# Attention stages: the last subtraction of the 8-bit rounding moved to the vector engine, key transposes moved ahead of the output projection

### What is the reference?

```python
ln_out = _ln(hidden_states, ln_w, ln_b)
q = _ln(_fp8_linear_pertensor(ln_out, wq, wq_scale, q_in_scale).reshape(b, s, g, hpg, d), qln_w, qln_b)
k = _ln(_fp8_linear_pertensor(ln_out, wk, wk_scale, k_in_scale).reshape(b, s, g, d), kln_w, kln_b)
v = _fp8_linear_pertensor(ln_out, wv, wv_scale, v_in_scale).reshape(b, s, g, d)
core = _gqa(q, k, v).reshape(b, s, nh * d)          # softmax(q k^T / sqrt(d)) v
...                                                  # xout: the same with keys and values of the context
cat = jnp.concatenate([core, xout], axis=-1)
catq = _div_clamp_fp8(cat, proj_smooth)              # clip to +-448, round to an 8-bit float
return jnp.einsum('bsi,oi->bso', catq, wproj) * (proj_in_scale * proj_w_scale)
```

### What was edited?

GpSimd no longer makes the subtraction `cat = tb - mb`; VectorE makes it, in its own step behind the key's normalisation `kn`. VectorE's order within a step is also changed: the three first parts of the rounding run together and then the three Newton parts of the inverse root, where they alternated before; the query's normalisation `qn` comes ahead of the maxima, and the key's behind them. On TensorE the two key transposes move from behind the projection to ahead of it.

```diff
@@ -1206,11 +1206,7 @@
                         lower_part(nc.gpsimd, aw, work, chunks, i, N_CHUNKS + i, aw["lower_pool"])
 
                 def step(i, o):
-                    u, soft, out8 = units(i, o, 0, 1, 3)
-                    if out8.live:
-                        pool.wait_ge(cadd_ready, out8.count(1, 1))
-                        wait_unit(pool, pj_done, out8.before(2))
-                        nc.gpsimd.tensor_tensor(cat[out8.o % 2][:], tb[:], mb[:], ALU.subtract).then_inc(cat_ready, 1)
+                    u, soft = units(i, o, 0, 1)
                     if soft.live:
                         pool.wait_ge(rsum_ready, soft.count(1, 1))
                         pool.wait_ge(exp_ready, soft.count(4, 4))
@@ -1228,7 +1224,7 @@
                     if own_kv and u.live and o in CrossHead.WITH_UNITS:
                         cross_head_pool(pool, nc, aw, work, minus_mean[:], i, o)
 
-                pipeline(pool, step, ROUNDS, WIDTH, 3, peel_last=True)
+                pipeline(pool, step, ROUNDS, WIDTH, 1, peel_last=True)
 
             @block.vector
             def _(dve):
@@ -1290,14 +1286,17 @@
                             catc.settle()
                             nc.vector.tensor_tensor(tb[:], yb[:], mb[:], ALU.add).then_inc(cadd_ready, 1)
 
-                    def normalised():
+                    def normalised_query():
                         dve.wait_ge(r_ready, u.count(1, 1))
-                        wait_unit(dve, t_done, u.before(1))
+                        wait_unit(dve, tq_done, u.before(1))
                         nc.vector.tensor_tensor(qn[:].rearrange("p (h d) -> p h d", d=D),
                                                 q_bank(u).rearrange("p (h d) -> p h d", d=D),
                                                 r6[:, 0:HU].unsqueeze(2).broadcast_to([P, HU, D]), ALU.mult
                                                 ).then_inc(qn_ready, 1)
+
+                    def normalised_key():
                         dve.wait_ge(v_ready, u.count(1, 1))
+                        wait_unit(dve, t_done, u.before(1))
                         nc.vector.tensor_tensor(kn[:].rearrange("p (h d) -> p h d", d=D),
                                                 kv_bank(u)[:, 0:KW].rearrange("p (h d) -> p h d", d=D),
                                                 r6[:, HU:HU + GU].unsqueeze(2).broadcast_to([P, GU, D]), ALU.mult
@@ -1305,11 +1304,9 @@
 
                     if u.live:
                         norm_guess()
-                    for part in range(3):
-                        if f8.live:
+                    if f8.live:
+                        for part in range(3):
                             round8(part)
-                        if u.live:
-                            newton(part)
                     if pj.live and pj.o % UT == UT - 1:
 
                         dve.wait_ge(pj_done, pj.count(1, 1))
@@ -1320,12 +1317,21 @@
                             dve.wait_ge(x_added, tile_of(i, o, 4) + 1)
                             nc.vector.bn_stats(k["stat6"][:, bass.ds(tile_of(i, o, 4), 1), :].rearrange(
                                 "p a c -> p (a c)"), xt)
+                    if u.live:
+                        for part in range(3):
+                            newton(part)
                     if f8.live:
                         round8(3)
+                    if u.live:
+                        normalised_query()
                     if sm.live:
                         maxima()
                     if u.live:
-                        normalised()
+                        normalised_key()
+                    if f8.live:
+                        dve.wait_ge(cadd_ready, f8.count(1, 1))
+                        wait_unit(dve, pj_done, f8.before(2))
+                        nc.vector.tensor_tensor(cat[f8.o % 2][:], tb[:], mb[:], ALU.subtract).then_inc(cat_ready, 1)
                     if pv.live:
                         dve.wait_ge(pv_done, pv.count(1, 1))
                         wait_unit(dve, cadd_ready, pv.before(1))
@@ -1448,6 +1454,12 @@
                             qcols = qT_ps[:].rearrange("p (g b h s) -> p g b h s", g=GU, b=2, h=HPG)[:, g, :, h, :]
                             last = nc.tensor.transpose(qcols, qn[:, a * P:(a + 1) * P], ident[:])
                         last.then_inc(tq_done, 1)
+                        pe.wait_ge(kn_ready, t.count(1, 1))
+                        wait_unit(pe, kT_ready, t.before(1))
+                        wait_unit(pe, exp_ready, t.before(1, 4))
+                        for a in range(GU):
+                            last = nc.tensor.transpose(kT_ps[:, a * P:(a + 1) * P], kn[:, a * P:(a + 1) * P], ident[:])
+                        last.then_inc(t_done, 1)
                     if pj.live:
                         gpj = pj.o % UT
                         if not own_kv and pj.static and pj.n == 0:
@@ -1463,13 +1475,6 @@
                                                         start=(gpj == 0 and a == 0 and part == 0),
                                                         stop=(gpj == UT - 1 and a == HU - 1 and part == 1))
                         last.then_inc(pj_done, 1)
-                    if t.live:
-                        pe.wait_ge(kn_ready, t.count(1, 1))
-                        wait_unit(pe, kT_ready, t.before(1))
-                        wait_unit(pe, exp_ready, t.before(1, 4))
-                        for a in range(GU):
-                            last = nc.tensor.transpose(kT_ps[:, a * P:(a + 1) * P], kn[:, a * P:(a + 1) * P], ident[:])
-                        last.then_inc(t_done, 1)
                     if u.live:
                         gp, tp = u.o % UT, (u.o // UT) % 2
                         if gp == 0:
```

### What did one profiled run look like?

How to read it: one execution, slowest core, us unless ns; L and a number is a source line. 1 busy time by engine, 2 the same in 40 slices (tenths; PEclk the granted TensorE clock), 3 DMA queues, 4 the chain that set the end, 5 groups by cost and what they waited for, 6 DMA issues and landing times. The chain is left out here.

```text
span 1182.6 us, 23732 instructions
## 1 busy us (share of the span) xinstructions
PE 897.4 (76%) x6878; PEld 793.9 (67%) x6878; DVE 909.8 (77%) x2442; ACT 727.6 (62%) x2471; POOL 391.3 (33%) x498
## 2 busy tenths in 40 slices
PE   3720066423999999999998469999999999997638
PEld 2610033213888888888888458888888888887627
DVE  7989989887888888888888447777777777776471
ACT  3454044374878878877887357777777777774313
POOL 0009900000334444444443443343333433333124
PEclk9865589756999999999999569999999999998559
DMA  6022100002000000000000120000000000000400
GB/s 217 1 108 71 36 1 0 0 0 107 2 2 0 0 0 0 0 0 0 0 0 1 46 79 6 6 6 9 4 4 4 9 4 4 0 0 1 147 19 18
DMA packets 18265, 26.95 MB, mean 23 GB/s; under 512 B 1264, under 2 KB 15408, under 8 KB 17456
## 3 DMA queue, kind: packets, MB, share of 16 engines
q1 hardware_dynamic: 17840, 25.41, 6.3%
q0 software_dynamic: 384, 1.05, 0.3%
HBM read 23.83 MB, written 2.62 MB: 22 GB/s over the span
## 5 line engine op out<-in xcount | busy, mean ns | idle before, releaser
L1213 POOL TENSOR_TENSOR c_cat<-c_tb,c_mb 128x512 fp32r<-128x512 bf16 x64 | 74.3, 1161 | 143.8 <-DVE c_tb L1291 143.8
L1213 POOL TENSOR_TENSOR s_cat<-s_tb,s_mb 128x512 fp32r<-128x512 bf16 x64 | 74.1, 1158 | 112.8 <-DVE s_tb L1291 112.8
L1386 ACT ACTIVATE c_p<-c_kT_sc_ps,c_nmax 128x64 f32<-128x64 f32 x256 | 76.7, 312 | 53.5 <-DVE c_nmax L1257 53.5
L1403 PE MATMUL s_qo_ps<-wq,s_xqf 128*128 128x512 f32 x256 | 76.0, 419 | 32.5 <-POOL s_xqf L1195 32.5
L1386 ACT ACTIVATE s_p<-s_kT_sc_ps,s_nmax 128x64 f32<-128x64 f32 x256 | 76.7, 312 | 26.8 <-DVE s_nmax L1257 23.8
L1403 PE MATMUL c_qo_ps<-wq,c_xqf 128*128 128x512 f32 x256 | 77.0, 423 | 17.2 <-DVE wv L645 17.1
L1461 PE MATMUL s_pj_ps<-wp,s_cat 128*128 128x256 f32 x512 | 79.6, 300 | 1.5 <-POOL s_cat L1213 1.5
L1461 PE MATMUL c_pj_ps<-wp,c_cat 128*128 128x256 f32 x512 | 79.0, 298 | 1.5 <-POOL c_cat L1213 1.5
L1218 POOL TENSOR_TENSOR c_pn<-c_p,c_rsum 128x256 f32<-128x256 f32 x64 | 39.2, 613 | 115.0 <-DVE c_rsum L1340 115.0
L1218 POOL TENSOR_TENSOR s_pn<-s_p,s_rsum 128x256 f32<-128x256 f32 x64 | 39.2, 613 | 112.0 <-DVE s_rsum L1340 112.0
L1333 DVE TENSOR_TENSOR c_yb<-c_qo_ps,c_ism 128x512 bf16<-128x512 f32 x64 | 44.3, 692 | 37.8 <-PE c_qo_ps L1438 37.8
(11 more groups left out here) (359 smaller groups left out, 2899.4 us busy)
## 6 DMA issues: line engine op xcount, KB each, us to landing
x_res<-in_x SPq DMA_DIRECT2D x4, 512.0 KB, 6.0
vT<-in_ctxT SPq DMA_DIRECT2D x2, 1024.0 KB, 10.8
tf_work<-in_wqT SPq DMA_DIRECT2D x2, 1024.0 KB, 5.9
tf_work<-in_wprojT SPq DMA_DIRECT2D x2, 1024.0 KB, 5.5
w_work<-in_wqxT SPq DMA_DIRECT2D x2, 1024.0 KB, 6.5
w_work<-in_wkvxT SPq DMA_DIRECT2D x2, 1024.0 KB, 8.2
c_ctx<-in_ctxT SPq DMA_DIRECT2D x16, 128.0 KB, 2.2
w_work<-in_wprojT SPq DMA_DIRECT2D x2, 1024.0 KB, 7.3
```

The lines of the kernel that those rows point to most:

```text
L1213: nc.gpsimd.tensor_tensor(cat[out8.o % 2][:], tb[:], mb[:], ALU.subtract).then_inc(cat_ready, 1)
L1386: nc.scalar.activation(pe_s[:, a * S:(a + 1) * S], sc_ps[:, a * S:(a + 1) * S], ACT.Exp, bias=nmax[:, a:a + 1], accum_out=psum_s[:, a:a + ...
L1403: last = nc.tensor.matmul(out_ap, x_col(h), w_pair[part][:, h, c0:c1], start=(n == 0), stop=(n == 2 * KC - 1))
```

### How long did it take before?

| What | Value |
|---|---|
| time before, median of 3 runs | 1182.81 us (1182.74 to 1183.97) |
| time of the profiled execution | 1184.29 us |
| span of its profile | 1182.6 us |
| mean granted TensorE clock | 0.881 of full speed |
| busy: PE, DVE | 897.4 us (76%), 909.8 us (77%) |
| busy: ACT, POOL | 727.6 us (62%), 391.3 us (33%) |
| self stage, 334.5 to 500 us: PE, DVE, ACT, POOL busy | 155.78, 134.47, 132.61, 68.15 us of 165.5 |
| cross stage, 740 to 900 us: PE, DVE, ACT, POOL busy | 155.43, 126.55, 115.40, 57.55 us of 160 |
| granted TensorE clock in these two stretches | 1.00 and 1.00 |

### Did it help?

The edit hardly moved the run time (-0.43%).

The changed kernel takes 1175.98 us (median of 8 runs, 1174.14 to 1178.36) where the kernel before, timed beside it, takes 1181.3 us (median of 8, 1178.16 to 1183.97). The ratio is 0.9957, with a 95% interval of 0.9943 to 0.997: 0.43% faster, a third of what was forecast.

A forecast was written before the change was run, and what follows sets the result against it. TensorE's idle time before the value product bounded the gain at 33 us. Half was expected, 10 us in self and 5 us in cross: 1182.8 - 15 = 1168 us, range 1155 to 1188 us.

The forecast's parts named there:

- The ceiling: Both stages: TensorE's idle time before the value product, 64 x 0.33 + 64 x 0.18 = 33 us, is the most to gain.
- The cross stage, where TensorE's step leaves the others room: Cross stage: half of its share of TensorE's idle time is gained, 64 x 0.08 = 5 us.
- VectorE occupies about 5.5 us afterwards: Self step: VectorE's occupancy rises from 4.73 to about 5.5 us, below the 5.77 us step, as tight as TensorE's 5.44 us.
- The lost interleave: VectorE's step: undoing the interleave adds about 0.3 us, as each rounding and Newton part waits for the one before.
- Half of the ceiling, 10 us, in self: Self stage: half of TensorE's idle time before the value product is gained, 64 x 0.16 = 10 us.
- strongest way to the slower side: Self: maxima, exponentials, key square and next sum close a 5.9 us ring; 8 us more, cross unchanged, 1191 us; slower 0.22.

### Why was the prediction wrong?

The direction was right and the size was not: 15 us were forecast, and 5.3 us were measured (1181.3 to 1175.98 us, ratio 0.9957).

**The main cause.** In the profiled executions, one of each kernel, the first 60 steps between evacuations (the instruction in which VectorE reads the value product out, once per step) took, in self, 344.91 us instead of 346.27 us, and in cross 363.55 us instead of 361.78 us: together nothing. In cross, one part of the change took back what another gave. VectorE's new order made the exponentials end later, and the key transposes, moved ahead of the projection on TensorE, may not start before the exponentials end. So TensorE's weight loads stood 0.22 us a cross step (5.6 us in 25) in front of them and its multiplications 0.11 us (2.7 us in 25), with the ready projection behind. With the key transposes alone put back behind the projection the kernel took 1167.2 us, 8.8 us less than the changed kernel's 1175.98 us, and the cross step fell from 6.083 to 5.923 us. With the maxima alone put back ahead of the query's normalisation that wait disappeared too, and the kernel took 1169.81 us. Put together from its parts, the change reads: the kernel before 1181.3 us (1179.97 us beside the next run), with VectorE's new order alone 1171.59 us, with the subtraction on VectorE as well 1167.2 us (a step within the noise of the two ratios), and with the key transposes moved ahead as well 1175.98 us.

In self another ring closed: VectorE's reduction, its chain up to the maxima, the exponentials, the key's square and the next reduction. One round takes 5.76 us in the changed kernel, which is the step.

**The ceiling: it held.** The prediction took TensorE's idle time in front of the value product, 33 us in all, as the most to be had. That wait did vanish in both stages, from 8.7 and 4.5 us in the two stretches of 150 us to 0.0 and 0.1 us, and the best kernel measured took 1167.2 us against the 1180.3 us of the kernel before beside it, 13 us less.

**"The cross stage, where TensorE's step leaves the others room": wrong, and this was the step that failed most.** The prediction saw that the key transposes would wait for the exponentials, and gave it no price where TensorE is the fuller engine (145.55 of 150 us busy in cross before, against 140.16 us in self). But what stands behind a wait in an in-order stream waits with it, and here that was the ready projection. Instead of 5 us less, the first 60 cross steps took 1.8 us more (363.55 instead of 361.78 us). With the transposes put back they took 354.26 us, 7.5 us less than before: without this wait the forecast for cross would have been too modest. That this kernel's 1167.2 us comes next to the forecast of 1168 us is luck: its 60 self steps gave 1.8 us of the 10 us forecast for self, its stage ends 5.8 us that were not forecast.

**"VectorE occupies about 5.5 us afterwards": a little too small, and not what decided.** The busy time alone is 143.22/26 = 5.51 us, and with the small waits between dependent parts (4.5/26 = 0.17 us) it is 5.68 us of a 5.76 us step. The prediction estimated 0.5 us for the subtraction: it takes 0.60 us from its start to the next instruction's start, while busy time grew by 0.49 us a step ((143.22 - 130.55)/26) from the kernel with the subtraction on GpSimd to the changed one. The lost interleave cost about 0.33 us (0.19 us of busy time and 3.6/26 = 0.14 us of waits), where 0.3 us were estimated. The Trainium skill's page "VectorE: DVE Perf Modes", section "What auto-detection actually checks", says that the faster two-source form needs every tensor to be 16-bit. By that rule, the trace agrees: the subtraction, with a 32-bit output, takes 680 ns, the addition of the same tiles with a 16-bit output 421 ns.

**"Half of the ceiling, 10 us, in self": wrong.** The first 60 self steps gained 1.4 us (346.27 to 344.91). The prediction chose a number between two limits instead of asking what else ends at that length, though it had named it: the ring of maxima, exponentials, key's square and next reduction, which it priced at 5.9 us and kept as its strongest way to the slower side. That the maxima would end some 0.3 us later was right: in self they start 3.62 us after the reduction instead of 3.25 us. What was missing is the slack to set against it. In the kernel before, the reduction started 0.53 us after the square's end, where 0.10 us is the shortest hand-over seen, so about 0.4 us were free, and the later maxima used them up. The ring closed at 5.76 us, against a step of 5.79 us before. Giving VectorE's time back did not help: with the subtraction back on GpSimd, VectorE had 0.54 us a step free (9.7 and 4.4 us in 26 steps) and the step was 5.808 us; with the key transposes put back as well it was 5.803 us. With the interleave of roundings and Newton parts restored, the maxima came 0.04 us earlier after the reduction, and the step was 0.03 us shorter.

**What wasn't forecast: the stage ends.** 6.0 of the 7.4 us between the two profiled executions came from the last units of the two stages, where the pipeline drains. From the last evacuation to the last residual addition, the stage took 6.01 and 6.02 us before and 4.64 and 4.65 us after, 2.7 us less for both. 0.50 us of each is the subtraction (1.15 us and its hand-over on GpSimd, 0.69 us on VectorE): with it back on GpSimd and TensorE's clock high, the stretch took 5.15 us. The other 0.87 us is the clock of TensorE in the last projection, 2.08 us instead of 1.21 us.

The other 3.3 us came in the three steps ahead of the last evacuation, 16.54 and 15.99 us before and 14.56 and 14.68 us after. Here VectorE's order, the subtraction's engine and the clock all changed, and no run parts them in full. In self the last two of these steps ran at a granted clock of 0.55 and 0.50 before and of 0.69 and 1.00 after. With VectorE's new order alone all three ran at 1.00 in both stages and took 13.84 and 13.90 us; with the subtraction alone moved, self's took 15.15 us and cross's 16.06 us. The last of the three, at 1.00, took 3.73 us with the subtraction on GpSimd and 3.44 or 3.45 us with it on VectorE.

### What carries over to other kernels?

When an instruction is moved forward in an in-order stream, list what it waits for and when that ends in the *new* order of the other engines: here one edit delayed the exponentials and the other moved their consumer ahead, and the kernel was 6 to 9 us faster with either one taken back. A wait in front of work that is ready holds that work up too. Where a step's idle times are removed and the step stays, look for a second ring of the same length before calling the engine with the new work the limit; giving that work back and timing the step tells in one run. A ring can be priced ahead: in the trace before, measure its slack at each hand-over, and set against it every delay that the new order brings (here, in self, 0.4 us of slack and nearly 0.4 us of delay). In a pipelined stage of many short steps, cut the difference into steady steps, ends and transitions: the ends can carry all of it.

### What did the runs show of the hardware?

**The clock in a drain.** Eight projection products take 2.08 us with TensorE's granted clock at its lower level (1.2 GHz) and 1.21 us at the higher (2.4 GHz). The last eight of each stage show both. With the subtraction on GpSimd, five of six stage ends ran them at the lower level and took 6.01 to 6.02 us from the last evacuation to the last addition; one ran them at the higher and took 5.15 us. With the subtraction on VectorE, eight of ten ran them at the higher level and took 4.64 to 4.66 us; in the other two the clock fell in their midst (1.68 and 1.71 us), and they took 5.11 and 5.15 us. Ahead of these eight, TensorE had waited 0.85 to 1.73 us in all 16 ends, and 0.85 to 1.72 us in the five at the lower level, so the length of that last wait doesn't sort them. Whether the subtraction's engine kept the clock up, or the phase of the whole run, can't be told from 16 ends.

**VectorE held by GpSimd.** A 128x6 scaling that takes 0.17 us took 3.25 us at the start of cross, while GpSimd ran one of its large subtractions. The timeline of the kernel before:

```profile
686.41 9.06 POOL L645 TENSOR_TENSOR wp<-w_work,wp 128x2048 fp32r<-128x2048 f32 x2 [5.18 <-ACT wp L727]
...
692.24 3.25 DVE L1251 TENSOR_SCALAR c_v<-c_v 128x6 f32<-128x6 f32 x1
```

It began with its inputs in place and ended as GpSimd's subtraction did (686.41 + 9.06 = 695.47). The same happens once per tile in the steady steps of the changed kernel, under GpSimd's copy of the tile: 0.58 us at 566.91, and 0.1 us a step on average (7.3 us in 26 scalings instead of the 4.4 us of 26 undisturbed ones; the kernel before has the same 7.3 us). The Trainium skill's page "SBUF — State Buffer", section "SBUF: two separate sides", says that VectorE and GpSimd share a pair of ports which one instruction holds until it is done, while "the other fully blocks"; on VectorE's side that goes for instructions in a two-port mode or with two inputs in SBUF. The trace agrees in that the scaling ended with GpSimd's subtraction; which mode the scaling ran in, it does not show. What is left on GpSimd isn't free for VectorE: here it costs 0.1 us a step.
